# One row of three heads is fetched by SyncE, row by row

## What was changed

The sixteenth row (k = 15) of heads 0, 2 and 4 leaves the gathers of both tiles, so that one part of each of these heads has seven gathers. VectorE writes the byte offsets of these rows to far_idx; SyncE sends them through HBM into one line of one partition, loads 16 of them at a time into registers, and issues one transfer of 1 KB for each row, 128 per head and tile. ScalarE waits for the two halves of a far row before it scales it, and TensorE adds it as the eighth of its part. The buffer of far rows has four places. SyncE's loads and stores are placed between these fetches.

```diff
@@ -45,6 +45,11 @@
     PARTS = 2
     KP = K // PARTS
     RING = 4
+    FAR_H = (0, 2, 4)
+    FAR_K = K - 1
+    NFAR = len(FAR_H)
+    FAR_SLOT = (0, 1, 2, 3, 1, 2)
+    FAR_REGS = 16
     G = 64
     HD = 64
     DI = H * HD
@@ -59,6 +64,23 @@
     SCALE = float(D) ** -0.5
     NFRONT, NLOADS = 4, 22
     NPOOL = 22
+
+
+    def far_of(n):
+
+        t, h, part = n // (H * PARTS), n // PARTS % H, n % PARTS
+        return t * NFAR + FAR_H.index(h) if h in FAR_H and part == FAR_K // KP else None
+
+    def near_rows(n):
+
+        return KP if far_of(n) is None else KP - 1
+
+    def near_before(n):
+
+        return 16 * sum(near_rows(m) for m in range(n + 1) if m % RING == n % RING)
+
+    NEAR = [near_before(CH * PARTS - RING + i) for i in range(RING)]
+    FAR_N = [n for n in range(CH * PARTS) if far_of(n) is not None]
 
     ctx = ExitStack()
     with ctx:
@@ -158,6 +180,11 @@
         cbm = sb("cbm", [P, G])
         Mp = sb("Mp", [P, H, G + 2])
         res = sb("res", [P, T, D])
+        far = sb("far", [P, 4, ROW])
+        far_idx = sb("far_idx", [P, T, NFAR], i32)
+        far_line = [rows[16 + t:17 + t, 0:P * NFAR].bitcast(i32) for t in range(T)]
+        far_dram = nc.dram_tensor("far_dram", [T, NFAR, P], i32, kind="Internal").ap()
+        table_bytes = tables.rearrange("a b -> (a b)").bitcast(mybir.dt.uint8)
 
 
         def place(buf, at, n):
@@ -223,7 +250,7 @@
 
             f_loaded=48, f_xn=1, f_xnT_ps=1, f_xnT=1, f_hlin_ps=1, f_hs=1, f_adjT_ps=1, f_adjT=1,
             f_agg_ps=1, f_x1=1, f_x1n=1, f_x1nT_ps=1, f_x1nT=1, f_qp_ps=4, f_qp=4,
-            f_sim_ps=4, f_sim=4, f_fs=2, f_exp=2, f_weights=2, x1_kept=1,
+            f_sim_ps=4, f_sim=4, f_fs=2, f_exp=2, f_weights=2, x1_kept=1, far_ready=2, far_out=32, far_in=32,
 
             idx_ready=2, part_scaled=PARTS * CH, part_added=PARTS * CH, chunk_saved=CH,
 
@@ -239,8 +266,10 @@
         )
         S = {name: ctx.enter_context(nc.semaphore(name)) for name in PER_BATCH}
         for name in ("w_front", "w_loaded", "s_pool", "s_act", "s_pe", "s_dve_a", "s_dve_w", "dve_step",
-                     "pool_turn", "dve_turn", "pe_turn"):
+                     "pool_turn", "dve_turn", "pe_turn", "far_turn"):
             S[name] = ctx.enter_context(nc.semaphore(name))
+        far_arrived = [[ctx.enter_context(nc.semaphore(f"far_arrived{g}_{half}")) for half in range(2)]
+                       for g in range(T * NFAR)]
         arrived = [ctx.enter_context(nc.semaphore(f"arrived{i}")) for i in range(RING)]
         block = ctx.enter_context(nc.Block())
 
@@ -332,6 +361,70 @@
                 sp.dma_start(out[b, :, :].rearrange("(t p) d -> p t d", p=P), res[:, :, :]).then_inc(S["stored"], 16)
 
 
+            far_groups = []
+
+            def far_column(b, t):
+
+                sp.wait_ge(S["far_ready"], b * T + t + 1)
+                sp.dma_start(far_dram[t, :, :].rearrange("g p -> p g"), far_idx[:, t, :],
+                             allow_slow_non_contiguous=True).then_inc(S["far_out"], 16)
+
+            def far_row(b, t):
+
+                sp.wait_ge(S["far_out"], b * 32 + 16 * (t + 1))
+                sp.dma_start(far_line[t], far_dram[t, :, :].rearrange("g p -> (g p)").unsqueeze(0)).then_inc(S["far_in"], 16)
+
+            def far_here(b, t):
+
+                sp.wait_ge(S["far_in"], b * 32 + 16 * (t + 1))
+                sp.sem_inc(S["far_turn"], 1)
+
+            def far_rows(b, t, g, beside={}):
+
+                at = t * NFAR + g
+                line = far_line[t].rearrange("o (g p) -> o g p", g=NFAR)
+                slot, n = FAR_SLOT[at], max((m for m in range(at) if FAR_SLOT[m] == FAR_SLOT[at]), default=None)
+                if n is not None:
+                    sp.wait_ge(S["part_added"], b * (PARTS * CH) + FAR_N[n] + 1)
+                elif after(b, 0):
+                    n = max(m for m in range(T * NFAR) if FAR_SLOT[m] == FAR_SLOT[at])
+                    sp.wait_ge(S["part_added"], b * (PARTS * CH) + FAR_N[n] + 1 - PARTS * CH)
+                sp.sem_inc(S["far_turn"], 1)
+                for p in range(0, P, FAR_REGS):
+                    for move in beside.get(p // FAR_REGS, ()):
+                        move()
+                    fetched = len(far_groups)
+                    far_groups.append((at, p))
+                    with ExitStack() as regs:
+                        far_at = [regs.enter_context(sp.register(f"far{fetched}_{k}")) for k in range(FAR_REGS)]
+                        sp.load(far_at, line[:, g, p:p + FAR_REGS])
+                        for k in range(FAR_REGS):
+                            v = sp.snap(far_at[k], donate=True, min_val=0, max_val=(H * NKV - 1) * ROW * 4)
+                            sp.dma_start(far[p + k:p + k + 1, slot, :].bitcast(mybir.dt.uint8),
+                                         table_bytes[bass.ds(v, ROW * 4)].unsqueeze(0)
+                                         ).then_inc(far_arrived[at][p // (P // 2)], 16)
+
+            def fetch(b):
+
+                far_here(b, 0)
+                far_rows(b, 0, 0)
+                if after(b, 0):
+                    load_back(b - 1) if not isinstance(b, int) or b > 1 else None
+                far_rows(b, 0, 1)
+                far_rows(b, 0, 2, {2: [lambda: far_column(b, 1)], 5: [lambda: far_row(b, 1)]})
+                far_here(b, 1)
+                if after(b, 1):
+                    store(b - 2)
+                far_rows(b, 1, 0)
+                if not isinstance(b, int) or b + 2 < NB:
+                    load_front(b + 2)
+                far_rows(b, 1, 1)
+                if isinstance(b, int) and b + 1 == NB:
+                    far_rows(b, 1, 2)
+                else:
+                    far_rows(b, 1, 2, {4: [lambda: far_column(b + 1, 0)], 7: [lambda: far_row(b + 1, 0)]})
+
+
             load_front(0)
             front_loads = [(w0T_s[:, :], w0T), (b0_r, b0), (wqpk_s[:, :], wqpk), (keys_s[:, :, :], keysT)]
             for dst, src in front_loads:
@@ -357,20 +450,23 @@
             assert len(front_loads) == NFRONT and len(loads) == NLOADS
             load_front(1)
             load_back(0)
-            load_front(2)
-            with sp.Fori(1, NB - 2) as i:
-                load_front(i + 2)
-                store(i - 1)
-                load_back(i)
-            for i in (NB - 2, NB - 1):
-                store(i - 1)
-                load_back(i)
+            far_column(0, 0)
+            far_row(0, 0)
+            fetch(0)
+            fetch(1)
+            with sp.Fori(2, NB - 2) as i:
+                fetch(i)
+            fetch(NB - 2)
+            fetch(NB - 1)
+            load_back(NB - 1)
+            store(NB - 2)
             store(NB - 1)
             sp.wait_ge(S["stored"], NB * 16)
 
             sp.wait_ge(S["pool_turn"], NB * (CH * PARTS + T))
             sp.wait_ge(S["dve_turn"], NB * T * 2)
             sp.wait_ge(S["pe_turn"], NB)
+            sp.wait_ge(S["far_turn"], NB * T * (NFAR + 1))
 
 
         @block.gpsimd
@@ -431,7 +527,7 @@
 
                             pool.wait_ge(S["part_added"], value)
                         pool.sem_inc(S["pool_turn"], 1)
-                        for k in range(KP):
+                        for k in range(near_rows(n)):
                             s = h * K + part * KP + k
                             pool.indirect_dma_start(
                                 out=ring[:, n % RING, k, :], out_offset=None, in_=tables,
@@ -458,11 +554,17 @@
                 for n in range(CH * PARTS):
                     t, h, part = n // (H * PARTS), n // PARTS % H, n % PARTS
                     act.wait_ge(S["f_weights"], b * 2 + (t + 1))
-                    full = 16 * KP
-                    act.wait_ge(arrived[n % RING], b * (CH * PARTS // RING * full) + (n // RING + 1) * full)
-                    for k in range(KP):
+                    act.wait_ge(arrived[n % RING], b * NEAR[n % RING] + near_before(n))
+                    for k in range(near_rows(n)):
                         s = h * K + part * KP + k
                         last = act.activation(ring[:, n % RING, k, :], ring[:, n % RING, k, :], ACT.Copy,
+                                              scale=wgt[p][:, t, s:s + 1])
+                    g = far_of(n)
+                    if g is not None:
+                        s = h * K + FAR_K
+                        for half in range(2):
+                            act.wait_ge(far_arrived[g][half], (b + 1) * (16 * P // 2))
+                        last = act.activation(far[:, FAR_SLOT[g], :], far[:, FAR_SLOT[g], :], ACT.Copy,
                                               scale=wgt[p][:, t, s:s + 1])
                     last.then_inc(S["part_scaled"], 1)
                     yield
@@ -632,8 +734,10 @@
                     if n % PARTS == 0 and not (isinstance(value, int) and value <= 0):
                         pe.wait_ge(S["chunk_saved"], value)
                     pe.wait_ge(S["part_scaled"], b * (PARTS * CH) + (n + 1))
```

(8 more changed lines are left out.)

## The program it belongs to

```python
q = (x @ Wq).reshape(b, n, HEADS, DIM) * DIM ** (-0.5)
kv_scores, indices = _pk(x, Wq_pk, pk_keys)            # 8 heads, top 16 of each
ind = indices + offsets[None, None, :, None]           # rows of a table of 8 * 16384 rows
k = jnp.einsum('bnhk,bnhkd->bnhd', kv_scores, keys_table[ind])
v = jnp.einsum('bnhk,bnhkd->bnhd', kv_scores, values_table[ind])
```

## Baseline

| | before |
|---|---|
| time, median of 3 runs | 10635.55 us (10632.81 to 10654.77) |
| profiled execution, its own time | 10638.24 us |
| its span | 10635.9 us |
| GpSimd (POOL) busy | 7823.5 us, 74% |
| TensorE (PE) busy | 7473.1 us, 70% |
| VectorE (DVE) busy | 5874.2 us, 55% |
| ScalarE (ACT) busy | 4372.8 us, 41% |
| DMA queue of the gathers | 393216 packets, 1074.27 MB, 34.1% of 16 engines |
| DMA queue of SyncE | 45274 packets, 32.91 MB, 1.0% |

### Profiler output for the unedited kernel

The page is one execution under the profiler, slowest core; times in us unless marked ns, Lnnn a source line. Parts: engine busy times, 40 slices in busy tenths (PEclk is TensorE's granted clock), DMA queues, the critical chain, the costliest instruction groups (busy, mean ns, idle before and its releaser), DMA issues.

```text
span 10635.9 us, 120921 instructions
## 1 busy us (share of the span) xinstructions
PE 7473.1 (70%) x35104; PEld 6095.6 (57%) x35104; DVE 5874.2 (55%) x23054; ACT 4372.8 (41%) x11010; POOL 7823.5 (74%) x8218
## 2 busy tenths in 40 slices
PE   4677777777667777677766777676777776677666
PEld 3465556555556655555655566555665555556554
DVE  5465555565555665555655555655556655546522
ACT  2344444444444444444444444444444444444441
POOL 5777777777777777777777777777777777777771
PEclk7787888888888888887888888878888788888886
DMA  3333333333333333333333333333333333333330
GB/s 102 106 107 104 108 107 108 108 107 106 108 108 107 107 105 108 108 108 107 108 105 108 108 108 108 106 105 108 107 108 108 105 108 108 108 108 106 105 106 24
DMA packets 439243, 1115.81 MB, mean 105 GB/s; under 512 B 139222, under 2 KB 174297, under 8 KB 438490
## 3 DMA queue, kind: packets, MB, share of 16 engines
q0 software_dynamic: 393216, 1074.27, 34.1%
q1 hardware_dynamic: 45274, 32.91, 1.0%
HBM read 1102.45 MB, written 4.19 MB: 104 GB/s over the span
## 4 chain that ended last, share of the span: by engine, by line
POOL 66%; issue 23%; PE 7%; ACT 2%; DVE 1%; DMA 1%; POOLq 0%; ACTq 0%; DVEq 0%
POOL ring L436 66%; PE bank L609 3%; PE wide L609 3%; ACT ring L465 1%; DMA ring<-in_tables,idx 1%; POOLq L432 0%; PE wide L734 0%; PE wide L809 0%; ACT att L530 0%; POOLq L433 0%; ACT att L455 0%; ACT qp L455 0%; ACT att L528 0%; PE wide L716 0%; DVE sim L1075 0%
## 5 line engine op out<-in xcount | busy, mean ns | idle before, releaser
L436 POOL DMA_INDIRECT ring<-in_tables,idx x8192 | 7817.5, 954 | 2596.7 <-issue 2566.0
L609 PE MATMUL bank<-ring,ident 128*128 128x256 f32 x16384 | 4663.9, 450 | 1520.9 <-ACT ring L465 1520.5
L465 ACT ACTIVATE ring<-ring,wgt 128x256 f32<-128x256 f32 x8192 | 3375.2, 495 | 4475.2 <-DMA ring<-in_tables,idx 4445.6
L609 PEld LDWEIGHTS bank<-ring,ident 128*128 128x128 f32 x16384 | 3701.8, 231 | 2378.5 <-ACT ring L465 1610.9
L970 DVE COPY kv<-bank 128x256 f32<-128x256 f32 x512 | 215.8, 422 | 1355.5 <-PE bank L609 1339.2
L455 ACT ACTIVATE att<-wide 128x512 f32<-128x512 f32 (+2 forms) x384 | 231.7, 604 | 1066.9 <-PE wide L609 636.0
L1097 DVE TENSOR_TENSOR att<-wide,causal 128x384 f32<-128x384 f32 x256 | 130.8, 552 | 737.7 <-PE wide L609 734.0
L1075 DVE TENSOR_TENSOR sim<-sim,bank 128x800 f32<-128x800 f32 x512 | 505.1, 987 | 17.7
L1077 DVE TENSOR_REDUCE fidx<-sim 128x16 f32<-128x800 f32 x512 | 504.7, 986 | 17.8
L1072 DVE TENSOR_TENSOR sim<-fpf,bank 128x800 f32<-128x800 f32 x512 | 502.9, 982 | 9.1
L734 PE MATMUL wide<-ident,att 128*128 128x128 f32 x768 | 131.0, 316 | 521.1 <-DVE att L1114 521.1
(11 more groups left out here) (245 smaller groups left out, 8759.3 us busy)
## 6 DMA issues: line engine op xcount, KB each, us to landing
ring<-in_tables,idx POOLq DMA_INDIRECT x8192
adja<-in_adj SPq DMA_DIRECT2D x32, 256.0 KB, 3.0
adjc<-in_adj SPq DMA_DIRECT2D x32, 256.0 KB
xa<-in_x SPq DMA_DIRECT2D x32, 128.0 KB, 2.2
out_x<-res SPq DMA_DIRECT2D x32, 128.0 KB
in_s<-in_inT SPq DMA_DIRECT2D x1, 2336.0 KB
fcd_s<-in_fcdT SPq DMA_DIRECT2D x1, 1024.0 KB
hout_s<-in_houtT SPq DMA_DIRECT2D x1, 1024.0 KB
```

The lines of the kernel that those rows point to most:

```text
L436: pool.indirect_dma_start(out=ring[:, n % RING, k, :], out_offset=None, in_=tables, in_offset=bass.IndirectOffsetOnAxis(ap=idx[p][:, t, s: ...
L465: last = act.activation(ring[:, n % RING, k, :], ring[:, n % RING, k, :], ACT.Copy, scale=wgt[p][:, t, s:s + 1])
L609: return pe.matmul(out_, lhsT, rhs, start=start, stop=stop)
```

## Expected

The prediction took GpSimd's gathers to bound the kernel: 10635 us, minus 242 us for 192 gathers removed, plus 25 us for the first batch, gives 10418 us. It predicted 10420 us, range 10385 to 10780.

## On the chip

New time over old: 1.0186, so slower.

| | before | after |
|---|---|---|
| time, median of 4 runs each | 10636.41 us | 10831.92 us (10817.88 to 10841.52) |
| ratio | 1 | 1.0186, 95% interval 1.0175 to 1.0198 |
| span of the profiled execution | 10635.9 us | 10816.1 us (its own time 10817.88) |
| gathers on GpSimd, mean of one | 8192, 954 ns | 8000, 957 ns |
| GpSimd waits for a place in the ring, in all | 30.7 us | 460.3 us |

The kernel became slower by 1.9%. The page after has these lines in place of the earlier trace rows: the chain that ended last by engine and by line, the costliest groups that matter, and the issues of SyncE. L403 is the row transfer, L400 the load of 16 registers, L532 the gather.

The account below looks back on a forecast made before the run.

Parts of the forecast that it names:

- GpSimd bounds the kernel before: GpSimd's gathers hold the chain of waits for 66% of the span; 256 gathers of a batch take 323 us.
- each of the 192 gathers taken away is worth 1.26 us, 242 us in all: On GpSimd, 6 of 256 gathers leave every batch, which takes 242 us off the path.
- ScalarE and TensorE pass a shorter period through: Both handle as many rows as before and have idle time behind the gathers, so the shorter period should pass through.
- SyncE has at most 0.41 us for a row, everything included: The new period of 250 gathers, 315 us, leaves SyncE 0.41 us for each of 768 rows per batch.
- I estimate 0.32 to 0.38 us, loads included: it fits, narrowly: SyncE's time per one-row transfer with register loads, estimated from earlier transfers and set against 0.41 us.
- The first batch pays once, 25 us: Offsets appear only when GpSimd starts; the first far row takes 45 us, wanted after 20 us, so 25 us is lost.
- The strongest way to the other side: SyncE sets the period if a row costs over 0.43 us; at 0.46 us, 11620 us. Slower by over 0.2%: chance 0.34.

## Afterwards

### Why the prediction was wrong

The main cause first: SyncE can't issue a batch's 768 one-row transfers of 1 KB, with their register loads, in the time that GpSimd takes for the gathers that are left. One row, all included, takes it 0.425 us ((10562.3 - 107.9) / 24576), so its batch takes 327 us; GpSimd took 323 us for 256 gathers and would have taken 315 us for 250. The kernel so runs at SyncE's pace: 10831.92 us instead of 10636.41, and the chain that ended last lies on SyncE's queue for 78%, on GpSimd for 0%.

- GpSimd bounds the kernel before, and each of the 192 gathers taken away is worth 1.26 us, 242 us in all: right. With every second register load left out and everything else as in the change, SyncE was quick enough, GpSimd set the pace again, and the kernel took 10453.09 us, 178 us or 1.7% less than before (0.9833, 0.9816 to 0.9849). What is missing of the 242 us is about what GpSimd waited longer for a place in the ring (100.0 us instead of 30.7).
- ScalarE and TensorE pass a shorter period through: right in the main, by that same run. There the chain that ended last lies on GpSimd for 58%, though on TensorE for 12% instead of 7%.
- SyncE has at most 0.41 us for a row, everything included (315 us / 768): right, and it was the number to compare with.
- "I estimate 0.32 to 0.38 us, loads included: it fits, narrowly", said of SyncE's time for a row: this is the step that failed, and 0.425 us was measured. The row alone begins every 0.32 us inside a group of 16, 0.03 more than the 0.29 us that the quickest single-partition loads at the start of the run suggested; that makes 246 us for 768. The 48 register loads take 1.26 us each and some 0.06 us of gaps, 63 us in all, and no row is issued meanwhile. That is 309 us, or 0.40 us a row: over the estimate, and still within the 315 us. About 18 us more go to the other transfers, the loop's turn (3.1 us in one batch looked at) and pauses that weren't split further; the estimate had no term for them, and they took SyncE over the limit. The estimate let the row's lower end hold the load as well, though no line of the trace before had a price for such a load.
- The price of a load was then measured at three sizes: 0.80 us for 8 registers, 1.26 for 16, 2.18 for 32, about 0.34 us a load and 0.058 us a register. The times follow it, with the same transfers in all three kernels: 11422.75 us with 8, 10831.92 with 16, 10490.03 with 32. The Trainium skill's page "DMA: Bandwidth & Descriptors", section "Latency and other measured facts", puts the floor of a tensor_load at about 600 ns. The medians here lie above it; by the line through the three sizes a load of one register would be 0.40 us, an estimate that no run here tested.
- The first batch pays once, 25 us: too low. With half the loads GpSimd stood still for 43 us of the first batch; in the changed kernel this is no term of its own, since SyncE never gets ahead.
- The strongest way to the other side was the right one, SyncE setting the period, named with the condition "over 0.43 us" for a row. That condition was set too high for its own sum, all rows at their pace plus the 313 us that the kernel before took beyond its gathers: 24576 x 0.42 + 313 is already 10635 us, the time before. At the measured pace it gives 10454 + 313 = 10767 us. The other 49 us of the profiled 10816 come from the start, where rows begin 15 us after the first gather of the kernel before, and from a longer end: 254 us follow SyncE's last row, where 214 us followed the last gather before. The 0.46 us given with it was too much, and the range, which ended at 10780, was too narrow above by 52 us.
- Contention wasn't it. A gather took 957 ns instead of 954, and the same number of small transfers was there in the run that took 10453.09 us. That run repeated half of its addresses, but the kernel with 32 registers to a load fetches exactly the rows of the change and took 10490.03 us. Nor was SyncE's own issue slowed: a row took it 0.23 us, where two loads into one partition at the start of the kernel before, when no gather ran, had taken 0.25 us each. The Trainium skill's page "Trainium Kernel Development and Optimization", section "Key Constraints", says that issuing from several engines only saves the sequencer's issue time, as all transfers run on the same 16 engines. The traces agree: HBM traffic stayed at 102 to 104 GB/s, and what changed hands was time of issue, 1.26 us of GpSimd for 128 rows against 51.6 us of SyncE.

### What to carry to other kernels

Work moved to an idle queue is worth its price only up to that queue's own period: divide the period that is wanted by the number of transfers, and compare it with every instruction that a transfer needs there, register loads and loop included. Where the sum comes close to the budget, move less: with two heads instead of three the same kernel took 10514.42 us, 1.1% less than before, with 96 us of slack in each batch on SyncE. Or make the transfer cheaper: load registers in large groups, since a load has a price of its own. With 32 registers to a load instead of 16, all three heads took 10490.03 us, 1.3% less than before.

### What the runs showed of the hardware

- A register load from SBUF on SyncE: 0.797, 1.257 and 2.179 us (medians) for 8, 16 and 32 registers, and SyncE issued no row meanwhile.
- A transfer of one 1 KB row, its address in a register, occupied SyncE's queue for 228 ns, with a move of 29 ns ahead of it, and began every 0.32 us; the loop's transfers on 128 partitions took 0.35 to 0.42 us.
- 24576 such transfers beside the gathers left a gather's time on GpSimd nearly as it was (957 ns instead of 954), though the gathers' packets took 37.4% of the engines' time instead of 34.1%.
